# A graph attention layer: results written over x and stored by SyncE after the last adjacency load

## What was changed

VectorE writes a unit's results over x in `xres`. `ot` and its two semaphores are gone, and with them VectorE's waits for a stored buffer and ScalarE's store. SyncE issues the stores, in program order behind all loads of adjacency: eight tiles (1 MB) to a transfer, the last eight tiles in pieces of 4, 2, 1 and 1.

```diff
@@ sync
             for f in range(RING, NH):
                 load_half(f)
+            def store(n, a, b):
+                sp.wait_ge(ot_ready, [u for u in range(NU) if first_tile(u) < n * BATCH + b][-1] + 1)
+                sp.dma_start(out_b[n, :, a:b, :], xres[:, n * BATCH + a:n * BATCH + b, :]).then_inc(out_stored, 16)
+
+            for n in range(NBATCH - 1):
+                store(n, 0, BATCH)
+            store(NBATCH - 1, 0, 4)
+            store(NBATCH - 1, 4, 6)
+            store(NBATCH - 1, 6, 7)
+            store(NBATCH - 1, 7, 8)
+            sp.wait_ge(out_stored, 16 * (NBATCH + 3))
@@ scalar
-            def store(u):
-                act.wait_ge(ot_ready, u + 1)
-                k, t, nt = first_tile(u) // 2, first_tile(u) % 2, ntiles_of(u)
-                act.dma_start(out_p[k // (BATCH // 2), k % (BATCH // 2), :, t:t + nt, :], ot[:, u % 2, 0:nt, :])\
-                   .then_inc(ot_out[u % 2], 16)
...
-            for n in range(NU + 2):
+            for n in range(NU + 0):
...
-                if 0 <= n - 2 < NU:
-                    store(n - 2)
...
-            for par in range(2):
-                act.wait_ge(ot_out[par], 16 * ((NU + 1 - par) // 2))
@@ vector, add_rows
-                if u >= 2:
-                    dve.wait_ge(ot_out[u % 2], 16 * (u // 2))
...
-                        last = v.scalar_tensor_tensor(ot[:, u % 2, t, :], in0=slots[:, u % 3, t * L + s, 0:D],
+                        last = v.scalar_tensor_tensor(xres[:, a + t, :], in0=slots[:, u % 3, t * L + s, 0:D],
                                                       scalar=att[:, t, s:s + 1],
-                                                      in1=xres[:, a + t, :] if s == 0 else ot[:, u % 2, t, :],
+                                                      in1=xres[:, a + t, :],
                                                       op0=ALU.mult, op1=ALU.add)
@@ vector, finish
-                if u >= 2:
-                    dve.wait_ge(ot_out[u % 2], 16 * (u // 2))
                 for t in range(nt):
-                    last = v.scalar_tensor_tensor(ot[:, u % 2, t, :], in0=acc[u % 2][:, t, :], scalar=rden[:, u % 2, t:t + 1],
-                                                  in1=ot[:, u % 2, t, :] if LD else xres[:, first_tile(u) + t, :], op0=ALU.mult, op1=ALU.add)
+                    last = v.scalar_tensor_tensor(xres[:, first_tile(u) + t, :], in0=acc[u % 2][:, t, :],
+                                                  scalar=rden[:, u % 2, t:t + 1], in1=xres[:, first_tile(u) + t, :], op0=ALU.mult, op1=ALU.add)
                 last.then_inc(ot_ready, 1)
```

## What the kernel has to compute

```python
def _L0_gnn_ref(input, adj, M, W, b, a):
    h = jnp.tanh(input @ W + b)
    inp = input @ W
    e = (h @ a)[:, 0]
    valid = jnp.sum(h, axis=1) != 0
    mask = (adj[:M] > 0) & valid[None, :]
    scores = jnp.where(mask, e[None, :], neg)
    m = jnp.max(scores, axis=1, keepdims=True)
    w = jnp.where(mask, jnp.exp(scores - m), 0.0)
    denom = jnp.sum(w, axis=1, keepdims=True)
    att = w / jnp.maximum(denom, 1e-30)
    return att @ inp

h = jnp.maximum(_layernorm(x, axis=-1), 0.0)      # x: 8192 x 256 float32
x = x + _L0_gnn_ref(h, adj, 8192, W, b, a)
return x
```

## Where the time went without the edit

| | us |
|---|---|
| median of three runs | 854.13 (853.58 to 855.78) |
| profiled execution, its own time | 854.49 |
| span of that execution | 852.7 |
| first and last store of a unit issued | 297.4, 849.6 |
| last two loads of adjacency issued by | 790.9 |
| ScalarE's last scan begins, as its data land | 812.23 |
| VectorE's last addition to a result begins | 849.04 |

### Profiler output for the unedited kernel

How to read it: one execution, slowest core, us unless ns; L and a number is a source line. 1 busy time by engine, 2 the same in 40 slices (tenths; PEclk the granted TensorE clock), 3 DMA queues, 4 the chain that set the end, 5 groups by cost and what they waited for, 6 DMA issues and landing times.

```text
span 852.7 us, 10189 instructions
## 1 busy us (share of the span) xinstructions
PE 604.0 (71%) x2498; PEld 436.3 (51%) x2498; DVE 535.7 (63%) x2473; ACT 533.8 (63%) x547; POOL 414.7 (49%) x456
## 2 busy tenths in 40 slices
PE   2746756675336788868887777877777777787776
PEld 1524534443125566656665555655555556565565
DVE  3447857875545667667657656764666576565775
ACT  2658978898855567566556556565656666565610
POOL 6413344431146746546664573556455365736442
PEclk9987898989655878787787877777787777777877
DMA  9999999999998999999999999999999999999712
GB/s 345 426 427 425 424 427 425 427 424 425 426 424 340 411 416 412 415 412 417 413 409 417 410 405 402 407 393 402 367 415 402 405 388 406 397 371 407 250 53 64
DMA packets 61405, 328.90 MB, mean 386 GB/s; under 512 B 11047, under 2 KB 12293, under 8 KB 27552
## 3 DMA queue, kind: packets, MB, share of 16 engines
q1 hardware_dynamic: 38016, 276.84, 79.1%
q0 software_dynamic: 18016, 42.46, 13.5%
q10 hardware_dynamic: 5312, 8.92, 2.9%
HBM read 319.88 MB, written 16.84 MB: 395 GB/s over the span
## 4 chain that ended last, share of the span: by engine, by line
DMA 58%; issue 17%; PE 6%; DVE 6%; ACT 5%; POOL 4%; SPq 2%; DVEq 2%; ACTq 0%; POOLq 0%
DMA adj_sb<-in_adj_dram 50%; DMA table<-arena 5%; ACT mask L441 4%; DMA arena<-table,idx 3%; POOL arena L410 3%; PE pT L612 2%; SPq L297 1%; PE pz L576 1%; PE packed L556 1%; PE pz L587 1%; POOL rstd L346 1%; DVE vals L731 1%; ACT arena L468 1%; POOL arena L355 1%; DVE arena L720 1%
## 5 line engine op out<-in xcount | busy, mean ns | idle before, releaser
L441 ACT ACTIVATE mask<-adj_sb 128x4096 uint8<-128x4096 int32 x127 | 459.5, 3618 | 222.4 <-DMA adj_sb<-in_adj_dram 222.3
L410 POOL DMA_INDIRECT arena<-table,idx x322 | 332.0, 1031 | 268.3 <-DVE idx L785 170.2
L556 PE MATMUL packed<-mask,shifts 128*128 128x512 f16 x512 | 170.7, 468 | 52.1 <-ACT mask L441 51.3
L556 PEld LDWEIGHTS packed<-mask,shifts 128*128 128x128 bf16 x512 | 56.1, 117 | 130.4 <-ACT mask L441 65.7
L605 PE MATMUL pT<-arena,wts 128*128 128x256 f32 x384 | 97.2, 405 | 4.7 <-DVE wts L841 4.5
L540 PE MATMUL pz<-arena 128*128 128x256 f32 x256 | 74.4, 442 | 34.6 <-DVE arena L706 24.0
L612 PE MATMUL pT<-arena,wts 128*128 128x256 f32 x256 | 92.7, 526 | 0.0
L887 DVE SCALAR_TENSOR_TENSOR ot<-pT,rden,ot 128x256 f32<-128x256 f32 x64 | 28.1, 479 | 98.2 <-PE pT L612 98.0
L612 PEld LDWEIGHTS pT<-arena,wts 128*128 128x128 f32 x256 | 73.3, 288 | 23.0 <-issue 7.4
L605 PEld LDWEIGHTS pT<-arena,wts 128*128 128x128 f32 x384 | 74.5, 201 | 15.6 <-DVE ot L887 3.2
L587 PE MATMUL pz<-which_e,back 128*128 128x12 f32 x256 | 52.4, 337 | 42.3 <-DVE which_e L821 32.3
(11 more groups left out here) (105 smaller groups left out, 811.2 us busy)
## 6 DMA issues: line engine op xcount, KB each, us to landing
adj_sb<-in_adj_dram SPq DMA_DIRECT2D x256, 1024.0 KB, 15.5
table<-arena POOLq DMA_DIRECT2D x32, 258.0 KB, 6.4
xres<-in_x_dram SPq DMA_DIRECT2D x8, 1024.0 KB, 24.8
out_dram<-ot ACTq DMA_DIRECT2D x31, 256.0 KB, 8.3
arena<-table,idx POOLq DMA_INDIRECT x322, 6.4
arena<-in_L_gnn_W_dram ACTq DMA_DIRECT2D x1, 256.0 KB, 8.4
out_dram<-ot ACTq DMA_DIRECT2D x2, 128.0 KB, 1.9
arena<-in_L_gnn_b_dram ACTq DMA_DIRECT2D x1, 128.0 KB, 11.5
```

Of the source, the lines that this page charges most:

```text
L410: pool.indirect_dma_start(out=slots[:, u % 3, s, :], out_offset=None, in_=table[:, :], in_offset=bass.IndirectOffsetOnAxis(ap=idx[:, u % 2 ...
L441: nc.scalar.activation(mask[:, f % MRING, :].rearrange("p (c o) -> p o c", o=2), adj_sb[:, f % RING, :].rearrange("p (o c) -> p o c", o=2) ...
L556: last = nc.tensor.matmul(packed[k % RING][:, :], shifts[:, NJ * i + j, :], words[:, j * BW:(j + 1) * BW], start=False, stop=(i == 1 and j ...
```

## Measured

The kernel now needs 1.3% less time.

| | before | after |
|---|---|---|
| median, us | 854.06 (853.58 to 855.78, 4 runs) | 843.97 (840.54 to 846.97, 4 runs) |
| ratio, 95% interval | | 0.987 (0.9847 to 0.9892) |
| profiled execution, its own time and span | 854.49, 852.7 | 845.14, 843.4 |
| scan of the last half but one begins | 804.98 | 784.24 |
| last quarter of adjacency scanned from | 812.23 | 794.85 |

The kernel is 10 us faster, where 18 were forecast. (The two medians alone give a ratio of 0.988, inside the interval.)

What follows compares the result with a forecast made beforehand. The prediction took the adjacency loads to bound the kernel from about 380 us on: 854.1 us, less 19 for stores moved behind the loads, plus 1 for crowded gathers, gave 836 us, range 830 to 844.

Steps and rivals of the forecast that it cites:

- The loads bind the kernel and the stores take 2.6 us per MB from them, 19 us.: Adjacency loads bound from about 380 us on; 7.3 MB of stores ahead of the last piece moved behind should free 19 us.
- The units have to come 4% faster, and ScalarE's waits of 39% and TensorE's idle quarter give room for it.: Between 380 and 780 us units must follow the sooner loads, some 4% faster; ScalarE's waits and TensorE's idle time give room.
- The stores fit behind the last load and crowd the gathers by 1 us.: In the about 40 us behind the last landing, the moved stores' 19 us fit; crowding the last units' gathers costs 1 us.
- On the other side, the stores could share the engines with the last loads and bring 856 us.: Six big stores might share engines with the last loads: last scan again near 812 us, gathers about 2 us more, 856 us.
- ScalarE's and VectorE's vanished waits are small.: ScalarE no longer stops for a finished unit before a scan, VectorE no longer waits for a stored buffer; both small.
- the forecast's price: DMA time the stores' queue took between 380 and 740 us: 13.0 us for 4.98 MB, so 2.6 us per MB.

## Looking back

### Why the direction was right and the gain only half of what was forecast

The main cause of the gain: the stores' bytes no longer stand ahead of the adjacency loads that set the pace. With the chain of a unit cut short (8 of the 16 multiplications that TensorE makes for the overflow places of a unit left out) and the big stores left out, so that neither disturbs, the kernel took 833.4 us against 853.6 us for the kernel before with the same cut: 20.2 us (on two chips; on the first the kernel before took 0.9 us less). The main cause of what is missing: in both profiled executions of the changed kernel the loads no longer set the pace, the serial chain of a unit does. Between 380 and 780 us ScalarE waited 33.0 and 5.5 us for loads, against 156.8 before, and 113.7 and 143.5 us for VectorE.

That the time came to lie inside the forecast's range, 0.03 us below its upper end, is luck: two of the four executions lay above it, and a step of the forecast failed.

- *The loads bind the kernel and the stores take 2.6 us per MB from them, 19 us.* Right. The scan of the last half but one began 20.7 us sooner. With six of the seven big stores put back between the loads, and all else as in the change, the kernel took 852.4 us against 855.2 before.
- *The units have to come 4% faster, and ScalarE's waits of 39% and TensorE's idle quarter give room for it.* This step failed. Busy shares say nothing of a chain in which the engines take turns. One pair of units, followed in the changed kernel, needed 18.93 us from the release of a unit's gathers through ten issues to the last landing, and 16.96 us of TensorE and VectorE in turn to the next release but one: 17.95 us a unit. Before, the loads gave a unit every 18.73 us in the mean, and to follow them 20.7 us sooner over 27 units it would have had to be 17.96 (18.73 - 20.7 / 27). That left next to no slack: in the mean the units came every 18.23 us, and the 29th ended 11.3 us sooner, not 20.7. With the chain cut they came every 17.98 us. The cut made the changed kernel 6.7 to 7.2 us faster (836.8 against 843.5 and 844.0), but the kernel before only 1.6 us. The difference, 5 to 6 us, is put down to the chain. But its period is not fixed. With the seven big stores left out, which changes nothing ahead of 769 us, one execution took 836.35 us, its units came every 18.06 us and ScalarE waited 119.3 us for loads: there the whole chain kept their pace. And the first eight of the 27 units took 17.62 us each in the kernel before and 17.93 in the changed one. What decides whether an execution falls behind is not known.
- *The stores fit behind the last load and crowd the gathers by 1 us.* They fit, but the term was too small where it can be told: with the chain cut, leaving the seven big stores out gave 3.4 us. There a gather issued in the burst took 8.35 us to land, and VectorE waited 4.77 us for it. Without the cut 3.2 to 3.7 us were measured, but the two profiled executions were 7.7 us apart before the first of these stores was issued, so these aren't shown to be crowding. The Trainium skill says in "DMA: Bandwidth & Descriptors", section "Issuing engines are not separate DMA queues", that transfers of all issuing engines run on the same 16 DMA engines and interleave; the 8.35 us, against a median of 3.0 us for the gathers issued from 780 to 815 us without the stores, agree.
- *On the other side, the stores could share the engines with the last loads and bring 856 us.* That did not happen: the same scan began at 784.24 us with 7 MB of stores issued behind its load and at 784.81 us without them. With the chain cut the scan of the last quarter, which waited for its load, began at 792.74 and 792.75 us. The Trainium skill says in "DMA: Bandwidth & Descriptors", section "Queues, rings and completion order", that a DMA engine takes the descriptors of a ring in ring order; both are issued by SyncE, and these times agree with it.
- *ScalarE's and VectorE's vanished waits are small.* Right: with results in place but the stores back between the loads 2.9 us were left, and 2.7 of them are what the forecast's price gives for the 1 MB that still lay behind.

The sum with measured terms: 20.2 us from the loads, 3.4 back for the crowding, 5 to 6 back for the chain leave 11 to 12 us; measured were 10.1 us, and 12.6 us when the kernel was timed again beside the one before. That the sum comes out is no check: its terms are differences between the same kernels' times. What is not settled is why one execution of the changed kernel takes 840.5 us and another 847.0. With the chain cut four executions lay within 1.4 us, but the kernel before spread over 5 us in 19, so the chain alone doesn't explain it.

### What to carry to other kernels

When bytes are taken from a saturated queue, first find the period of the next limit: follow one item of work through the engines that take turns on it, from release to release, in the trace of before. Idle shares of single engines are no measure of that room. Where it comes out near the period that is needed (here 17.6 to 18.2 us against 17.96), look at more than one execution. And a saturated DMA share doesn't show that the loads are waited for; the waits of the engine that uses them do (33.0 us after against 156.8 before, at the same share of 1.01).

### What the runs showed of the hardware that was not expected

Taking work from TensorE slowed the rest of its work. With 8 of the 16 multiplications for the overflow places of a unit left out in the kernel before, the granted clock fell from 0.78 to 0.64 of full speed between 600 and 740 us; both are means over time at 1.2 and at 2.4 GHz, and in the second most of the stretch was at 1.2. By stretch, the kernel before:

```profile
600.00:740.00 140.00, 108.21 (x456) 80.51 (x455) 90.00 (x428) 85.68 (x72) 76.54 (x74) 0.78 1.01 397
```

and with the cut:

```profile
600.00:740.00 140.00, 111.05 (x401) 79.44 (x404) 90.69 (x429) 85.69 (x72) 76.13 (x75) 0.64 1.01 398
```

55 matmuls fewer, and TensorE busy for 3 us more. Ahead of that it had less to do in each unit while the loads kept the units' pace. The Trainium skill says in "TensorE: Matmul & The Clock Gate", section "Part 1: The HAM clock gate (the "warmup" mystery)", that the throttled state is the default and activity lifts it; the fall from 0.78 to 0.64 with less work agrees.
